# Four graph layers: the bilinear product moved into TensorE's opening in place of fillers, masks in two steps

## The diff under test

The two bilinear weight matrices become the first loads. `bilinear_right` runs directly behind the warm-up and `bilinear_whole` ahead of the first values. Of the fourteen fillers the four numbered 0 to 3 stay, and one warm-up multiplication goes. `make_masks` is split: `edge_mask` makes the mask of layers 0 and B, `all_mask` the one of C, D and E, each with its own semaphore. The PSUM banks of nearly all steps and the orders of all four computing engines are assigned anew; the functions themselves and what they compute are otherwise as before. Of the orders only the first part is shown.

```diff
 TOPK_ROUNDS = 2
 BANKS, BANK_WORDS = 8, 512
 
-WARM_UP = 7
+WARM_UP = 6
 
...
@@ -254,11 +253,11 @@
             def load(dst, src, into):
                 sp.dma_start(dst, src).then_inc(sem(into), 16)
 
+            load(wl_in[:, :, :], wl, "wl_in")
+            load(alt_in[:, :, :], alt, "wl_in")
             load(w1_in[:, 1, :, :], w1[1], "w1_in1")
             load_x(0)
             load(w1_in[:, 0, :, :], w1[0], "w1_in0")
-            load(wl_in[:, :, :], wl, "wl_in")
-            load(alt_in[:, :, :], alt, "wl_in")
             load_x(1)
             load_adj(0)
             load_x(2)
@@ -352,8 +351,8 @@
                 nc.gpsimd.tensor_tensor(res[k + 1][:, p, g, :], res[k][:, p, g, :], above(p, g), ALU.add)\
                     .then_inc(sem(f"t{X}"), 1)
 
...
@@ -568,7 +567,7 @@
             def scores0(u, after=None):
                 p, g = where(u)
                 bank_free(after)
-                pe.wait_ge(*done("mk", p))
+                pe.wait_ge(*done("mka", p))
                 pe.wait_ge(*done("xbl", u))
                 pe.wait_ge(*done("xbr", u))
                 z = bank("z", u)
...
@@ -619,7 +618,7 @@
             def scores(X, u, after=None):
                 p, g = where(u)
                 bank_free(after)
-                pe.wait_ge(*done("mk", p))
+                pe.wait_ge(*done("mka" if X == "B" else "mkb", p))
                 pe.wait_ge(*done({"B": "xn", "D": "wcD", "E": "wcE"}[X], u))
                 dst = bank(f"z{X}", u)[:, 0:NODES]
                 nc.tensor.matmul(dst, val[:, p, g, COL[X]:COL[X] + 1].to_broadcast([P, P]), ident[:, :], start=True,
...
@@ -664,7 +663,7 @@
             def scores_c(u, after=None):
                 p, g = where(u)
                 bank_free(after)
-                pe.wait_ge(*done("mk", p))
+                pe.wait_ge(*done("mkb", p))
                 pe.wait_ge(*done("gc", p))
                 dst = bank("sC", u)[:, 0:NODES]
                 mm(dst, ident_bf[:, :], masks[:, p, g, :], True, False)
...
@@ -672,229 +671,219 @@
                     ins = mm(dst, qT(p, c)[:, g, :], cols(hT1[:, p, c, :], g), False, c == KC - 1)
                 ins.then_inc(sem("sC"), 1)
 
+            fill(0)
             warm_up()
-            fill(0)
-            turn_w1(1)
+            bilinear_right()
             fill(1)
             fill(2)
             fill(3)
-            fill(4)
-            fill(5)
-            fill(6)
-            fill(7, after=("w1tc1", 0))
-            score_columns(1)
+            turn_w1(1)
+            spread_b1()
+            score_columns(1, after=("t1c", 0))
+            turn_w1(0, after=("w1tc1", 0))
             turn_norm(0, 0)
-            turn_norm(0, 1)
-            fill(8)
-            spread_b1()
-            turn_w1(0)
+            bilinear_whole()
+            turn_norm(0, 1, after=("w1tc0", 0))
+            score_columns(0, after=("lo0", 0))
             values0(1, 0, after=("coefl1", 0))
             values0(1, 1, after=("lo0", 1))
-            score_columns(0, after=("w1tc0", 0))
-            bilinear_right(after=("lo0", 0))
-            values0(0, 0, after=("b1p", 0))
-            turn_norm(0, 2, after=("xbr", 0))
-            turn_norm(0, 3, after=("coefl0", 0))
-            values0(0, 1)
+            turn_norm(0, 2, after=("b1p", 0))
+            values0(0, 0, after=("coefl0", 0))
+            values0(0, 1, after=("xbr", 0))
+            turn_norm(0, 3, after=("xbr", 1))
             turn_norm(0, 4)
-            turn_norm(0, 5)
-            bilinear_whole(after=("lo0", 2))
             scores0(0, after=("xbl", 0))
-            fill(9, after=("xbr", 1))
-            scores0(1, after=("t1c", 0))
-            values0(1, 2, after=("xbl", 1))
-            values0(1, 3, after=("lo0", 4))
-            values0(0, 2, after=("lo0", 5))
-            values0(0, 3, after=("az", 1))
-            values0(0, 4, after=("az", 0))
-            values0(1, 4, after=("xbl", 2))
-            turn_norm(0, 6, after=("lo0", 3))
-            scores0(2, after=("xbr", 2))
-            values0(1, 5, after=("xbr", 3))
-            turn_norm(0, 7, after=("xbl", 3))
-            scores0(3)
-            turn_weights0(0, after=("xbl", 4))
-            turn_weights0(1, after=("lo0", 6))
-            values0(1, 6, after=("az", 2))
-            bilinear_bias(after=("xbr", 4))
-            scores0(4, after=("az", 3))
-            values0(0, 5, after=("xbr", 5))
-            attend0(0, after=("pc", 0))
-            attend0(1, after=("pc", 1))
-            values0(0, 6, after=("xbl", 5))
-            scores0(5, after=("xbr", 6))
+            scores0(1, after=("xbl", 1))
+            values0(0, 2, after=("lo0", 3))
+            values0(1, 2, after=("lo0", 2))
+            values0(1, 3, after=("az", 0))
+            values0(1, 4, after=("az", 1))
+            turn_norm(0, 5, after=("lo0", 4))
+            turn_norm(0, 6)
+            values0(0, 3)
+            values0(0, 4, after=("xbr", 2))
+            turn_norm(0, 7, after=("xbr", 3))
+            turn_weights0(0, after=("xbl", 2))
+            scores0(2, after=("xbl", 3))
+            scores0(3, after=("xbl", 4))
+            turn_weights0(1, after=("xbr", 4))
+            values0(0, 5, after=("lo0", 5))
+            values0(0, 6, after=("lo0", 6))
             values0(0, 7, after=("lo0", 7))
-            values0(1, 7, after=("eu", 0))
-            turn_weights0(2, after=("az", 4))
-            turn_weights0(3, after=("xbl", 6))
-            scores0(6, after=("az", 5))
-            scores0(7, after=("xbr", 7))
-            fill(10, after=("eu", 1))
-            attend0(2, after=("pc", 3))
-            attend0(3, after=("az", 6))
-            fill(11, after=("pc", 2))
-            sum_w2(after=("az", 7))
-            values_b(0, after=("xbl", 7))
-            values_b(1, after=("eu", 2))
-            fill(12, after=("b2s", 0))
-            turn_weights0(4, after=("eu", 3))
-            scores("B", 0, after=("xn", 0))
-            scores("B", 1, after=("cc", 0))
-            values_b(2)
-            values_b(3, after=("xn", 1))
-            turn_weights("B", 0, after=("mxB", 1))
+            attend0(0, after=("az", 3))
+            values0(1, 5, after=("pc", 1))
+            scores0(4, after=("az", 2))
+            values0(1, 6, after=("pc", 0))
+            attend0(1, after=("xbl", 5))
+            scores0(5, after=("xbl", 6))
+            turn_weights0(2, after=("xbr", 6))
+            turn_weights0(3, after=("xbl", 7))
+            scores0(6, after=("eu", 0))
+            values0(1, 7, after=("xbr", 5))
+            attend0(2, after=("pc", 2))
+            attend0(3, after=("eu", 1))
+            sum_w2(after=("az", 5))
+            values_b(0, after=("az", 6))
+            scores0(7, after=("eu", 2))
+            values_b(1, after=("eu", 3))
+            scores("B", 0, after=("b2s", 0))
...
-            fill(13, after=("rl2", 7))
...
             w1_high(1)
+            copy_t1()
+            coef_high(1)
             relu_copy0(0)
+            copy_w1t0()
+            w1_high(0)
             relu_copy0(1)
-            coef_high(1)
-            w1_high(0)
-            copy_w1t0()
             coef_high(0)
             bias1()
+            m_high()
             relu_copy0(2)
-            copy_t1()
             relu_copy0(3)
             relu_copy0(4)
-            relu_copy0(5)
-            m_high()
             leaky0(0)
             leaky0(1)
             exponentials0(0)
...
@@ -1330,14 +1319,17 @@
                 nc.vector.tensor_scalar(norm[:, p, g, :], res[k][:, p, g, :], mv[:, p, g, 0:1], 0.0,
                                         ALU.subtract, ALU.max).then_inc(sem(f"norm{k}"), 1)
 
-            def make_masks(p):
+            def edge_mask(p):
                 once(dve, p, "masking")
                 dve.wait_ge(sem(f"adj_in{p // G}"), 16)
                 nc.vector.scalar_tensor_tensor(out=mask0[:, p, :, :], in0=adj_s[:, p, :, :], scalar=0.0,
                                                in1=offdiag[:, :].unsqueeze(1).to_broadcast([P, G, P]),
-                                               op0=ALU.is_le, op1=ALU.mult)
+                                               op0=ALU.is_le, op1=ALU.mult).then_inc(sem("mka"), 1)
+
+            def all_mask(p):
+                dve.wait_ge(sem(f"adj_in{p // G}"), 16)
                 nc.vector.tensor_scalar(masks[:, p, :, :], adj_s[:, p, :, :], 0.0, NEG, ALU.is_equal, ALU.mult)\
-                    .then_inc(sem("mk"), 1)
+                    .then_inc(sem("mkb"), 1)
 
             def bias_values0(half, u):
                 p, g = where(u)
@@ -1471,301 +1463,306 @@
...
             make_ones()
             blank_constants()
+            copy_w1t1()
             statistics(0, 0)
+            statistics(0, 1)
             mean_and_variance(0, 0)
-            copy_w1t1()
-            statistics(0, 1)
             mean_and_variance(0, 1)
             above_mean(0, 0)
+            w1_low(1)
+            statistics(0, 2)
+            statistics(0, 3)
```

(384 more changed lines are left out.)

397 lines of the change are left out of this document (135 added, 262 removed), and 27 rows, old and new, of tables (BANK, GROUPS).

## The program it belongs to

```python
h = relu(layernorm(x)); x = x + L0(h)   # two GAT layers inside: 4 heads of 128, then 1 head of 256
h = relu(layernorm(x)); x = x + L1(h)   # bilinear scores
h = relu(layernorm(x)); x = x + L2(h)   # additive scores, the 16 largest weights of each row kept
h = relu(layernorm(x)); x = x + L3(h)   # additive scores

def L1(x, adjacency_matrix, W, b, attn):
    h = einsum('bni,oi->bno', x, W) + b
    ha = einsum('bmi,ij->bmj', h, attn)
    scores = einsum('bmj,bnj->bmn', ha, h)
    scores = where(adjacency_matrix == 0, -inf, scores)
    x_out = einsum('bmn,bnd->bmd', softmax(scores), h)
    return elu(x_out)

def gat_layer(x, mask, W, a_src, a_dst, bias):      # L0, mask = (adj > 0) | eye
    xl = x @ W
    e = leaky_relu(asrc[:, :, None, :] + adst[:, None, :, :], 0.2)
    e = where(mask, e, -1e9)
    return einsum('bsdh,bshf->bdhf', softmax(e, axis=1), xl) + bias
```

## Where the time went without the edit

| | us |
|---|---|
| time, median of 2 | 126.14 (126.13 to 126.15) |
| the profiled execution's own time | 125.99 |
| its span on the slowest core | 124.3 (cores 123.1 to 124.3) |
| TensorE busy | 117.8 (95%) |
| VectorE busy | 103.2 (83%) |
| ScalarE busy | 87.8 (71%) |
| GpSimd busy | 62.4 (50%) |
| chain that ended last: TensorE, VectorE, ScalarE | 80%, 8%, 8% |

### One profiled run, no edit

One profiled execution on the slowest core, in us unless ns is written; L12 is line 12 of the kernel. 1 busy time (PEld: TensorE's weight loads), 2 busy tenths in 40 slices (PEclk: granted clock), 3 DMA queues, 4 the chain that ended last, 5 costly groups with the idle time before them and its releaser, 6 DMA issues.

```text
span 124.3 us, 2791 instructions; the slowest of 8 cores (123.1 to 124.3 us)
## 1 busy us (share of the span) xinstructions
PE 117.8 (95%) x815; PEld 104.3 (84%) x815; DVE 103.2 (83%) x405; ACT 87.8 (71%) x319; POOL 62.4 (50%) x95
## 2 busy tenths in 40 slices
PE   6999999999999999999999999999999899999950
PEld 4887998999999999999999999898887678877520
DVE  1249689999995975999997978399999999997791
ACT  2314258999999999843288156768778977899950
POOL 2131410391586865676554877359576414754300
PEclk9999999999999999999999999999999999999997
DMA  3699992000000000000000000000000000000233
GB/s 104 164 320 292 370 290 74 3 0 0 5 0 0 0 5 0 0 3 0 0 8 3 0 0 5 0 0 0 3 5 0 0 0 0 0 0 11 84 124 130
DMA packets 4257, 6.22 MB, mean 50 GB/s; under 512 B 657, under 2 KB 2705, under 8 KB 4114
## 3 DMA queue, kind: packets, MB, share of 16 engines
q1 hardware_dynamic: 3952, 6.03, 15.3%
q10 hardware_dynamic: 290, 0.01, 0.1%
HBM read 4.99 MB, written 1.05 MB: 49 GB/s over the span
## 4 chain that ended last, share of the span: by engine, by line
PE 80%; DVE 8%; ACT 8%; POOL 1%; issue 1%; DVEq 0%; ACTq 0%
PE ps L448 65%; PE ps L553 3%; PE ps L586 3%; PE ps L577 3%; PE ps L637 2%; ACT work L1029 2%; ACT val L1013 2%; PE ps L625 2%; ACT work L993 1%; DVE res L1462 1%; PE ps L542 1%; ACT work L1000 1%; DVE work L1455 1%; PE ps L486 1%; DVE res L1469 1%; ACT work L1007 1%
## 5 line engine op out<-in xcount | busy, mean ns | idle before, releaser
L448 PE MATMUL ps<-w_s,split 128*128 128x260 f32 (+1 forms) x192 | 26.7, 290 | 0.0
L321 POOL TENSOR_TENSOR rstd<-mv,minus_half 128x1 f32<-128x1 f32 x32 | 18.0, 584 | 13.6 <-DVE mv L1318 13.4
L448 PEld LDWEIGHTS ps<-w_s,split 128*128 128x128 f32 x192 | 24.1, 189 | 0.1
L448 PE MATMUL ps<-val,work 128*128 128x256 f32 x64 | 18.2, 386 | 0.1
L1311 DVE BATCH_NORM_STATS2 stats<-res 128x6 f32<-128x256 f32 x32 | 13.1, 414 | 4.5 <-DMA res<-in_x 2.8
L448 PE MATMUL ps<-w_in,hTf 128*128 128x258 f32 x64 | 16.3, 386 | 0.4 <-ACT hTf L962 0.4
L345 POOL TENSOR_SCALAR work<-work,rden 128x128 f32<-128x128 f32 x24 | 9.7, 407 | 13.8 <-DVE rden L1414 13.6
L327 POOL TENSOR_TENSOR work<-work,rden 128x512 f32<-128x512 f32 x8 | 8.8, 1106 | 13.3 <-DVE rden L1360 13.3
L448 PEld LDWEIGHTS ps<-w_in,hTf 128*128 128x128 f32 x64 | 11.2, 190 | 2.5 <-issue 1.1
L339 POOL TENSOR_TENSOR split<-work,split 128x512 fp32r<-128x512 f32 x8 | 10.6, 1327 | 5.3 <-DVE split L1385 5.3
L976 ACT ACTIVATE work<-work,nmax 128x128 f32<-128x128 f32 x32 | 12.4, 404 | 0.0
(11 more groups left out here) (113 smaller groups left out, 302.3 us busy)
## 6 DMA issues: line engine op xcount, KB each, us to landing
w_in<-in_w SPq DMA_DIRECT2D x4, 256.0 KB, 8.2
res<-in_x SPq DMA_DIRECT2D x4, 256.0 KB, 7.0
rows_s<-in_rows SPq DMA_DIRECT2D x1, 1024.0 KB, 11.0
out<-res SPq DMA_DIRECT2D x8, 128.0 KB, 2.3
adj_s<-in_adj SPq DMA_DIRECT2D x2, 256.0 KB, 7.5
w_in<-in_w SPq DMA_DIRECT2D x1, 512.0 KB, 8.6
wl_in<-in_wl SPq DMA_DIRECT2D x1, 256.0 KB, 5.7
alt_in<-in_alt SPq DMA_DIRECT2D x1, 256.0 KB, 6.1
```

The source lines that it names most:

```text
L321: nc.gpsimd.tensor_tensor(rstd[:, p, g:g + 1], mv[:, p, g, 1:2], minus_half[:, :], ALU.pow)\
L448: return nc.tensor.matmul(out_, lhsT, rhs, start=start, stop=stop)
```

## On the chip

The kernel now needs 3.1% more time.

The changed kernel takes 130.02 us (median of 11 runs, 129.49 to 131.15) against 126.14 (125.86 to 128.07, 10 runs): 1.031 of the time before, with a 95% interval of 1.028 to 1.034. It is slower, where 124.9 us was forecast. Medians and ranges here count every execution, while the ratios and their intervals leave out those in which the cores of a die ran longer at a lower granted clock.

What follows compares the result with a forecast made beforehand. TensorE was taken to bound the kernel from 4.8 to about 88 us; 3.7 us saved less a 2.5 us wait gave a 1.2 us gain, so 124.9 us, 123.0 to 127.0 in 8 cases of 10.

Steps and rivals of the forecast that it cites:

- Ten fillers and a warm-up multiplication are worth 3.7 us at most.: On TensorE's queue: ten removed fillers give 3.2 us, one warm-up multiplication fewer 0.5 us, 3.7 us at most.
- a filler costs what it holds the queue: On TensorE, never idle from 4.8 to about 88 us: each removed filler is worth about 0.32 us.
- TensorE will wait for the bias column, 2.5 us.: Before `bilinear_right`: TensorE arrives at 4.5 us, bl_col lands at 7.0 us, so TensorE sits for about 2.5 us.
- The two matrices, expected to be there when TensorE came: Opening loads: the two matrices go first and should be there by 4.5 us, when TensorE reaches `bilinear_right`.
- the wait costs only its length: Opening: the wait of about 2.5 us comes off the 3.7 us saving, leaving a net gain of 1.2 us.
- priced the moved products at nothing: TensorE's queue: the two bilinear products are only moved, with no cost counted for them.
- The late layers, bound by VectorE, may not pass a gain on.: Behind 88 us VectorE is nearly full; the 1.2 us earlier start is kept only if VectorE's whole order moves too.
- The strongest way to the other side, 127.5 us,: Feature loads and idle wait coincide, no product before about 8 us, last two layers wait on VectorE: near 127.5 us.

## Looking back

### Why the time rose, and where the prediction went wrong

The kernel took 130.02 us, where 124.9 was forecast. The main cause is a wait for a load that the first product doesn't read. The product of the two bilinear weight matrices (`bilinear_right`), moved to the front of TensorE's queue, waits on a semaphore that it shares with a third, 1 KB load, the bias column. That load is issued third on ScalarE's queue, and TensorE sat idle for 2.7 to 3.8 us until it landed. With that load on a semaphore of its own the kernel took 125.64 us instead of 130.02.

The wait cost more than its length, since TensorE ran at half speed behind it. With the wait filled with multiplications of ones, the bias column landing as late as ever, the kernel took 127.37 us: the product, which had taken 2.4 to 3.2 us, took 1.64 or 1.65 on every core. Not all of that hangs on the wait: with the wait gone and nothing in its place the product still took 1.65 to 3.22 us, as it then stood in TensorE's slow start.

On the slowest cores the sum is this. The first values, the first product of the first layer, start at 20.51 us instead of 10.67, 9.8 later: 4.2 us is work moved ahead of them (the two bilinear products 1.62 and 1.73, `score_columns(0)` 0.81), 3.8 the wait, 1.6 the first product at half speed (3.22 less 1.62), 1.4 the second, `bilinear_whole` (3.17 less 1.73), and 1.2 comes off as the remainder, with six fewer multiplications of ones in that stretch. Behind the first values the kernel is 6.2 us shorter (107.4 for 113.6). Together that is 3.6 us more, the difference of the spans, 127.9 and 124.3.

Point by point:

- *Ten fillers and a warm-up multiplication are worth 3.7 us at most.* The size came out near, in part by luck: apart from the moved 4.2 us, the opening is 1.2 us shorter and the rest 2.1 us, 3.3 in all, both taken as remainders. But the reason given, that a filler costs what it holds the queue, was wrong. Taking the five late fillers alone out of the kernel before gave 0.15 us, not 1.6. Four of them stood where TensorE would have waited: what the next transposes read left GpSimd 26.7 us behind the start of `bilinear_whole` with them and 26.6 without. How much of their time was freed here by the new order, and how much by their removal, was not separated.
- *TensorE will wait for the bias column, 2.5 us.* Right in kind, too small: 3.8 us on the slowest core. The landing at 7.0 us was one core's number. On the other cores of that same profile the column landed up to 6.2 us after its issue, at about 8.0 us, and in the changed kernel it landed between 7.2 and 8.4. The slowest core sets the time, so the latest landing counts. Issued first instead of third, the column landed 2.6 to 3.2 us after its issue, and the kernel took 126.62 us. The two matrices, expected to be there when TensorE came, were late too on some cores: with the column on its own semaphore, TensorE waited 0.2 to 1.1 us for the second of them on five of eight.
- *The step that failed: the wait costs only its length.* The forecast took 2.5 us of waiting from 3.7 of saving and priced the moved products at nothing, with no term for TensorE's speed. The warm-up of the kernel before showed it already: eight multiplications took 3.78 us, 0.47 each, where later ones held the queue for 0.32. That is the cost of TensorE's slow start. In the kernel before it fell on fillers; in the changed one on a product of 8 matmuls, with a median of 634 ns for 379. The product took 3.22 us for 1.62, so that is 1.6 us, with 1.2 to 1.5 us more in the second product on four cores (1.4 on the slowest). Of the 5.1 us between forecast and result 3.0 is this term, 1.3 the size of the wait and 0.4 the size of the saving. The last 0.4 is mostly that the medians lie 3.9 us apart and the profiled spans, which this sum goes by, 3.6.
- *The late layers, bound by VectorE, may not pass a gain on.* They passed everything on: from the first values to the end it was 107.3 to 108.1 us in every variant of the new order, whether those started at 13.2 or at 20.5 us.
- *The strongest way to the other side, 127.5 us,* named the idle wait and no product before about 8 us (it was 8.42 on the slowest core), but laid the rest on late layers waiting for VectorE. The direction was this one, the reason only half.

The Trainium skill, page "DMA: Bandwidth & Descriptors", section "Queues, rings and completion order", says that a load's semaphore increment lands only after every earlier write of that DMA engine, across its queues. The trace agrees: bias column and `w1_in1`, a 256 KB matrix issued 0.1 us ahead of it on the other queue, landed 0.1 to 0.7 us apart on seven of eight cores of the changed kernel (1.4 on the other), the column last each time, and the column came early when nearly nothing stood ahead.

The Trainium skill, page "TensorE: Matmul & The Clock Gate", section "What's actually happening", says that the throttled clock is the default and activity releases it. The trace agrees: the first seven multiplications of the changed kernel took 628 to 632 ns (median) on every core, those behind 6 us in the longer warm-up 391, and on core 0 the granted clock was 0.51 for the 3.2 us behind 3.2 us of idling.

What stays open: the fall of the clock in the second product. It came on four of eight cores of the changed kernel and on one with the wait filled, each time behind transposes and two-column matmuls with no idle time directly before, and on none with the semaphore split. With the column issued first it came on two, on one of them behind a wait of 1.36 us for weights. Also, two repairs together (own semaphore, four more multiplications) brought only 125.32 us, 0.8 under the kernel before: the multiplications ran at half speed too.

### What to carry to other kernels

Before a step is moved to the front, look at each load under its semaphore: count only those that it reads, and take the landing from the latest core and by what is issued ahead of it. Then give the step the speed that TensorE has at that place: the first 4 to 7 us here, and on several cores the time right behind a wait of 2.7 to 3.8 us, ran at half speed, so that useful work there costs up to double what it costs later. A filler's price is read from what waits next, not from its length: five of them, at about 0.3 us each, were worth 0.15 together.

### What the runs showed of the hardware

- The granted clock's column reads 1.00 over the first 5 us on every core of every profile, while multiplications of ones took 628 ns there: with sixteen in the warm-up, until about 5 us on the slowest core and until about 4 on five others, and 391 ns (median) behind 6 us. Where the clock has not yet risen once, matmul durations tell it and the column doesn't.
- A load of 1 KB took 5.4 to 6.6 us to land as the third of its queue, behind 256 KB matrices on the other, and 2.6 to 3.2 us as the first.
- The granted clock fell to its lower level without idle time in front of it: 0.52 from 14 to 16 us on one core whose TensorE had not idled since 1.24 us.
